# A recommender tower on one core: layer 1 in separate sums of one chunk, own tiles of two blocks in one step, and a new order of the early steps

### What does this kernel compute?

```python
# 512 samples, 40 fields, embeddings of 32
e = stack([tbl_f[ids[:, f]] for f in range(40)], axis=1)        # tables of 1000 to 125000 rows
iidx, jidx = triu_indices(40, k=1)                              # 780 pairs of fields
z = einsum('bpd,pde,bpe->bp', e[:, iidx], W_pairs, e[:, jidx])  # one 32x32 matrix per pair
h = concatenate([z, dense_ctx], axis=1)                         # 780 + 16
h = maximum(h @ W_top1 + b_top1, 0)                             # layer 1: 512 wide
h = maximum(h @ W_top2 + b_top2, 0)                             # 256 wide
y = h @ W_top3
```

### Which lines change?

Each chunk of layer 1 is now a sum of its own: its two halves are placed behind two units from unit 12 on, one behind each unit, two behind units 12, 22, 30, 38, 46 and 49, none behind a unit with a transpose. Before, chunks 2 and 3, and 4 and 5, were summed together in PSUM, and the steps were placed by a list of groups. That gives 20 sums instead of 12 to take out and 16 additions instead of 8 on GpSimd. A layer 1 step or transpose now stands ahead of the burst of its unit. Own tiles of blocks 0 and 1, and of 2 and 3, are made in one unit, as those of later blocks were. The early steps are written out by hand, with other one-hots on ScalarE and the table splits elsewhere. Bursts, groups and layer 1 steps are as many as before.

```diff
-SPLIT_AT = {(0, 1): 1, (1, 2): 2, (2, 6): 3}
+SPLIT_AT = {(0, 3): 1, (1, 1): 2, (2, 7): 3}
 WARM_UP = 11
-ON_ACT = [(0, 2), (0, 4), (0, 7), (1, 0), (1, 3), (1, 6), (2, 0), (2, 3), (2, 5), (2, 7),
-          (3, 1), (3, 3), (3, 5), (3, 7), (3, 9)]
+ON_ACT = [(0, 2), (0, 3), (0, 7), (1, 2), (1, 6), (1, 7), (2, 4), (2, 5),
+          (2, 6), (2, 7), (3, 0), (3, 2), (3, 3), (3, 5), (3, 9)]
...
-OWN_WITH = {4: [], 5: [4, 5], 6: [], 7: [6, 7], 8: [], 9: [8, 9]}
-TURNED = [k for k in range(NK) if len(OWN_WITH.get(k, [])) == 2]
+OWN_WITH = {k: [k - 1, k] if k % 2 else [] for k in range(NK)}
+TURNED = [k for k in range(NK) if OWN_WITH[k]]
...
-        for own in OWN_WITH.get(k, [k]):
+        for own in OWN_WITH[k]:
...
-XT_AFTER = {3: 3, 4: 5, 5: 6, 6: 10, 7: 10, 8: 14, 9: 14}
-HOT_BEFORE = {("transpose", 0): [(0, 8)], ("group", 0): [(1, 2)], ("transpose", 1): [(1, 6)], ("group", 1): [(2, 2)],
-              ("group", 2): [(2, 2)], ("transpose", 2): [(2, 4)], ("group", 7): [(3, 2)], ("group", 9): [(3, 2)],
-              ("group", 10): [(3, 3)], ("group", 12): [(3, 3)]}
-EARLY = [((1,), (27, 29, 35, 37, 39, 41, 47, 49)),
-         ((2, 3), (51, 53, 57, 59, 63, 65, 65, 65, 67, 69, 69, 71, 73, 73, 75, 75)),
-         ((4, 5), (83, 85, 89, 89, 91, 91, 91, 91, 93, 93, 95, 95, 97, 97, 99, 99))]
-LATE = [(6, 0), (6, 1), (6, 2), (6, 3)]
+NU = NG // 2
+assert NG == 2 * NU == 2 * NBURST
+EARLY_STEPS = [("hot", 0, 8), ("transpose", 0), ("hot", 1, 8), ("transpose", 1), ("hot", 2, 1), ("unit", 0),
+               ("hot", 2, 4), ("unit", 1), ("hot", 2, 3), ("transpose", 2), ("unit", 2), ("burst", 0), ("burst", 1),
+               ("transpose", 3), ("unit", 3), ("hot", 3, 2), ("unit", 4), ("hot", 3, 2), ("burst", 2), ("hot", 3, 2),
+               ("unit", 5), ("hot", 3, 2), ("burst", 3), ("hot", 3, 2), ("unit", 6), ("burst", 4), ("transpose", 4),
+               ("burst", 5)]
+TRANSPOSE_AT = {10: 5, 17: 6, 23: 7, 31: 8, 39: 9}
+LAYER_1_FROM, LAYER_1_TWICE_AT = 12, (12, 22, 30, 38, 46, 49)
 W1_SPLIT = 2
 W1_LOADS = {6: (1, W1_SPLIT), 7: (W1_SPLIT, NC)}
 MLP_AT = 6
 MLP_LOADS = 2 * 16
-EARLY_MM = [(M1 * e + m, m, c, half, c == chunks[0] and half == 0, c == chunks[-1] and half == 1)
-            for e, (chunks, _) in enumerate(EARLY) for m in range(M1) for c in chunks for half in range(2)]
+EARLY_CHUNKS = range(1, NC - 1)
+EARLY_MM = [(M1 * e + m, m, c, half) for e, c in enumerate(EARLY_CHUNKS) for m in range(M1) for half in range(2)]
 def step_plan():
-    units = []
-    g = 0
-    for k in range(NK):
-        own = len(OWN_WITH.get(k, [k]))
-        units += [(k, list(range(g, g + own)))] if own else []
-        units += [(k, [g + own + 2 * i, g + own + 1 + 2 * i]) for i in range(k)]
-        g += own + 2 * k
-    first = {k: min(g[0] for b, g in units if b == k) for k in range(NK)}
-    early_at = [at for chunks, ats in EARLY for at in ats]
-    assert all(len(ats) == 2 * M1 * len(chunks) for chunks, ats in EARLY)
-    steps = [("transpose", 0), ("group", 0), ("transpose", 1), ("group", 1), ("group", 2), ("group", 3), ("transpose", 2)]
-    bursts = 0
+    steps = []
+    hots = [0] * len(OH_BLOCKS)
+    for what, k, *count in EARLY_STEPS:
+        if what == "hot":
+            steps += [("hot", (k, c)) for c in range(hots[k], hots[k] + count[0])]
+            hots[k] += count[0]
+        else:
+            steps += [("group", 2 * k), ("group", 2 * k + 1)] if what == "unit" else [(what, k)]
+    bursts = len([k for what, k in steps if what == "burst"])
+    begin = len([k for what, k in steps if what == "group"]) // 2
     early = 0
-    for k, groups in units[3:]:
-        steps += [("group", g) for g in groups]
-        g = groups[-1]
-        while 2 * bursts + 1 <= g - 3:
+    for u in range(begin, NU):
+        steps += [("group", 2 * u), ("group", 2 * u + 1)]
+        beside = []
+        if u in TRANSPOSE_AT:
+            beside = [("transpose", TRANSPOSE_AT[u])]
+        elif u >= LAYER_1_FROM:
+            beside = [("layer 1", n) for n in range(early, early + 1 + (u in LAYER_1_TWICE_AT))]
+            early += len(beside)
+        if u < NU - 1:
+            steps += beside
+        while bursts <= u - 2:
             steps.append(("burst", bursts))
             bursts += 1
-        transpose_next = g >= first[k] + XT_AFTER.get(k + 1, NG) - 1 and ("transpose", k + 1) not in steps
-        while early < len(early_at) and early_at[early] <= g:
-            steps.append(("layer 1", early))
-            early += 1
-        if transpose_next and k + 1 < NK:
-            steps.append(("transpose", k + 1))
+    steps += beside
     assert bursts == NBURST - 2
     steps += [("layer 1 short", 0), ("burst", bursts), ("burst", bursts + 1), ("layer 1 short", 1)]
-    steps += [("layer 1 late", n) for n in range(len(LATE))]
-    with_hot = []
-    chunks = [0] * len(OH_BLOCKS)
-    for step in steps:
-        for j, n in HOT_BEFORE.get(step, []):
-            with_hot += [("hot", (j, c)) for c in range(chunks[j], chunks[j] + n)]
-            chunks[j] += n
-        with_hot.append(step)
+    steps += [("layer 1 late", m) for m in range(M1)]
     for j, k in enumerate(OH_BLOCKS):
-        at = with_hot.index(("hot", (j, OH_CHUNKS[j] - 1)))
-        assert at < with_hot.index(("transpose", k)) and (k == 0 or at > with_hot.index(("transpose", k - 1)))
-    assert [k for what, k in with_hot if what == "transpose"] == list(range(NK))
-    assert [j for what, j in with_hot if what == "layer 1"] == list(range(len(EARLY_MM)))
-    return with_hot
+        at = steps.index(("hot", (j, OH_CHUNKS[j] - 1)))
+        assert at < steps.index(("transpose", k)) and (k == 0 or at > steps.index(("transpose", k - 1)))
+    assert [k for what, k in steps if what == "transpose"] == list(range(NK))
+    assert [g for what, g in steps if what == "group"] == list(range(NG))
+    assert [m for what, m in steps if what == "burst"] == list(range(NBURST))
+    assert [n for what, n in steps if what == "layer 1"] == list(range(len(EARLY_MM)))
+    return steps
...
-            unit, _, _, _, first, last = EARLY_MM[k]
-            if first:
+            unit, _, _, half = EARLY_MM[k]
+            if half == 0:
                 assert user is None
                 waits[step] = (blocks, units)
-            user = None if last else "layer 1"
+            user = None if half == 1 else "layer 1"
...
+        kept_in = [h1_more[:, n, :] for n in range(2 * M1)]
+        kept_in += [emb[:, n, :, :].rearrange("p t f -> p (t f)") for n in (2, 3, 0, 1)]
+        kept_in += kept_in[0:M1]
...
-            for n in range((len(EARLY) - 1) * M1):
+            for n in range(len(kept_in)):
                 m = n % M1
                 pool.wait_ge(h1_kept, M1 + n + 1)
                 if n >= M1:
                     pool.wait_ge(h1_joined, n - M1 + 1)
-                nc.gpsimd.tensor_tensor(h1_part[:, m, :], h1_part[:, m, :], h1_more[:, n, :],
+                nc.gpsimd.tensor_tensor(h1_part[:, m, :], h1_part[:, m, :], kept_in[n],
                                         ALU.add).then_inc(h1_joined, 1)
...
-                elif what == "layer 1" and EARLY_MM[k][5]:
+                elif what == "layer 1" and EARLY_MM[k][3] == 1:
                     unit, m = EARLY_MM[k][:2]
                     act.wait_ge(mlp_in, MLP_LOADS)
                     act.wait_ge(h1_early, unit + 1)
                     if unit >= M1:
-                        nc.scalar.activation(h1_more[:, unit - M1, :], ps_x[:, :], ACT.Copy).then_inc(h1_kept, 1)
+                        if unit >= 4 * M1:
+                            act.wait_ge(h1_joined, unit - 4 * M1 + 1)
+                        nc.scalar.activation(kept_in[unit - M1], ps_x[:, :], ACT.Copy).then_inc(h1_kept, 1)
...
-                dve.wait_ge(h1_joined, (len(EARLY) - 2) * M1 + m + 1)
+                dve.wait_ge(h1_joined, len(kept_in) - M1 + m + 1)
...
-                    c, m = LATE[k]
+                    c, m = NC - 1, k
...
-                    unit, m, c, half, first, is_last = EARLY_MM[k]
+                    unit, m, c, half = EARLY_MM[k]
                     cols = slice(half * B // 2, (half + 1) * B // 2)
-                    if first:
+                    if half == 0:
                         pe.wait_ge(moved, SHARED_BANK_WAITS[what, k][0])
...
-                                                start=first, stop=is_last)
-                    if is_last:
+                                                start=half == 0, stop=half == 1)
+                    if half == 1:
                         last.then_inc(h1_early, 1)
```

More of the change, by code:

```diff
@@ L351, in dlrm_tower @@
         h1_more = tbl_oh[:, 0:2 * M1 * B].rearrange("p (m b) -> p m b", m=2 * M1)
+        kept_in = [h1_more[:, n, :] for n in range(2 * M1)]
+        kept_in += [emb[:, n, :, :].rearrange("p t f -> p (t f)") for n in (2, 3, 0, 1)]
+        kept_in += kept_in[0:M1]
+        assert len(kept_in) == (len(EARLY_CHUNKS) - 1) * M1
```

### What did one profiled run look like?

The page is one execution under the profiler, slowest core; times in us unless marked ns, Lnnn a source line. Parts: engine busy times, 40 slices in busy tenths (PEclk is TensorE's granted clock), DMA queues, the critical chain, the costliest instruction groups (busy, mean ns, idle before and its releaser), DMA issues.

```text
span 181.0 us, 4820 instructions
## 1 busy us (share of the span) xinstructions
PE 170.5 (94%) x2134; PEld 56.1 (31%) x2134; DVE 143.8 (79%) x140; ACT 52.4 (29%) x53; POOL 106.0 (59%) x114
## 2 busy tenths in 40 slices
PE   6788898899999999999699999999999999999994
PEld 6433332233322222322122222332222224232362
DVE  1798989985699999999869999798799986781600
ACT  3799895891100201121011111102110011102511
POOL 2787777777777777777777777777940013022000
DMA  5998223230247960421000001010000000000000
GB/s 155 340 406 307 33 86 77 60 125 11 38 143 166 339 231 16 117 72 15 14 15 15 15 15 18 11 18 13 14 0 4 0 0 4 0 4 2 0 4 0
DMA packets 7789, 13.12 MB, mean 73 GB/s; under 512 B 2164, under 2 KB 4728, under 8 KB 7768
## 3 DMA queue, kind: packets, MB, share of 16 engines
q1 hardware_dynamic: 4552, 10.71, 17.5%
q0 software_dynamic: 3072, 1.58, 5.5%
q10 hardware_dynamic: 144, 0.52, 0.8%
HBM read 12.67 MB, written 0.00 MB: 70 GB/s over the span
## 4 chain that ended last, share of the span: by engine, by line
PE 49%; POOL 35%; issue 11%; DMA 3%; DVE 0%
POOL emb L496 35%; PE ps_z L711 16%; PE ps_t L697 15%; PE ps_x L745 8%; PE ps_t L757 4%; DMA idx<-ids 2%; PE ps_t L731 2%; PE ps_t L689 1%; DMA emb<-tbl,idx 1%; PE ps_t L724 1%; PE ps_x L670 1%; PE ps_z L768 1%; DVE prod L625 0%
## 5 line engine op out<-in xcount | busy, mean ns | idle before, releaser
L611 DVE TENSOR_TENSOR prod<-ps_t,xt 128x1024 f32<-128x1024 f32 x100 | 116.8, 1219 | 18.1 <-PE ps_t L697 15.3
L496 POOL DMA_INDIRECT emb<-tbl,idx x96 | 94.8, 987 | 31.8 <-issue 29.0
L697 PE MATMUL ps_t<-xt,w_sb 32*64 32x512 f32 x720 | 53.2, 613 | 0.0
L711 PE MATMUL ps_z<-prod,ones 128*32 128x512 f32 x400 | 53.1, 604 | 0.0
L519 ACT ACTIVATE hot_act<-ids,neg_ramp 128x2048 fp8e4<-128x2048 int16 x15 | 28.9, 1992 | 0.0
L504 POOL TENSOR_TENSOR late_z<-late_z,tbl_oh 128x512 f32<-128x512 f32 x8 | 10.1, 1286 | 26.9 <-ACT tbl_oh L549 26.8
L745 PE MATMUL ps_x<-late_z,late_w 128*32 128x256 f32 x320 | 22.2, 379 | 0.0
L711 PEld LDWEIGHTS ps_z<-prod,ones 128*32 128x32 f32 x400 | 8.0, 108 | 40.4 <-DVE prod L611 23.5
L697 PEld LDWEIGHTS ps_t<-xt,w_sb 32*64 32x64 f32 x720 | 12.4, 129 | 23.2 <-issue 14.2
L571 DVE TENSOR_SCALAR hot_dve<-ids,ramp 128x2048 bf16<-128x2048 int16 x19 | 13.6, 756 | 3.8 <-DMA ids<-ids_oh 3.8
L745 PEld LDWEIGHTS ps_x<-late_z,late_w 128*32 128x32 f32 x320 | 10.4, 110 | 18.4 <-issue 16.2
(11 more groups left out here) (65 smaller groups left out, 85.0 us busy)
## 6 DMA issues: line engine op xcount, KB each, us to landing
ids<-ids_oh SPq DMA_DIRECT2D x3, 512.0 KB, 8.2
emb<-tbl,idx POOLq DMA_INDIRECT x96, 2.4
late_w<-w SPq DMA_DIRECT2D x1, 1280.0 KB, 9.8
tbl_oh<-small_tables SPq DMA_DIRECT2D x2, 512.0 KB, 7.3
w_sb<-w_pairs SPq DMA_DIRECT2D x1, 704.0 KB, 4.1
tbl_oh<-small_tables SPq DMA_DIRECT2D x1, 640.0 KB
w_sb<-w_pairs SPq DMA_DIRECT2D x1, 640.0 KB
w_sb<-w_pairs SPq DMA_DIRECT2D x1, 576.0 KB, 5.2
```

The lines of the kernel that those rows point to most:

```text
L496: nc.gpsimd.indirect_dma_start(emb[:, n % E_RING, t, u * D:(u + 1) * D], None, tables[field], bass.IndirectOffsetOnAxis(ap=idx[:, at:at + ...
L611: nc.vector.tensor_tensor(prod[:, g % PROD_RING, :].rearrange("p (i b) -> p i b", i=2), ps_t[PAIR[g]][:, :].rearrange("p (i b) -> p i b", ...
L697: last = nc.tensor.matmul(o[cols, :], w_sb[s * D:(s + 1) * D, at:at + P // 2], xt[s * D:(s + 1) * D, kk, :], start=True, stop=True)
L711: last = nc.tensor.matmul(ps_z[q * D:(q + 1) * D, :], ones[:, v * D:(v + 1) * D], prod[:, t // 2 % PROD_RING, t % 2 * B:(t % 2 + 1) * B], ...
```

### What were the times without the change?

| | |
|---|---|
| time, median of 3 | 183.48 us |
| the profiled execution: time, span | 182.78 us, 181.0 us |
| granted TensorE clock | 1.00 |
| busy PE, DVE, ACT, POOL | 170.5, 143.8, 52.4, 106.0 us |
| products L611 (VectorE) | 100 of 1219 ns, 116.8 us; 15.3 us idle before them for L697 |
| layer 1 L745 (TensorE) | 320 matmuls, 40 steps |
| one-hot matmuls end, last gather issue | about 47.5 us, about 133 us |

### What happened to the run time?

New time over old: 0.973, so faster.

The changed kernel took 178.09 us (median of four runs, 177.83 to 178.55) against 183.28 us before; the ratio is 0.973 with a 95% interval of 0.968 to 0.978. The span of the profiled execution went from 181.0 to 176.2 us. The granted TensorE clock was 1.00 in both. Ratios compare the executions that were not in the slow state, and medians are over all executions of a kernel.

A forecast was written before the change was run, and what follows sets the result against it. TensorE's work behind block 7's look-ups, landing at 89.9 us, sets the end; before, units run at VectorE's pace. Earlier start 1.5, fewer steps 2.15 and idle time 0.4 us sum to 4.1 us: 179.4 us, range 177.2 to 181.6.

The forecast's parts named there:

- Unit 24 starts 1.5 us earlier, near 91.6: At transpose 7: unit 24 starts after the transpose and one burst, near 91.6 instead of 93.10 us, 1.5 us earlier.
- Five layer 1 steps less behind the start of unit 24, 2.15 us: From unit 24 to the tail: 28 layer 1 steps left instead of 33, 5 x 0.43 = 2.15 us less TensorE work.
- seven such steps ahead of the transpose: Ahead of transpose 7: 7 layer 1 steps in the kernel before, 12 in the changed one.
- Idle time closed by even placing, 0.4 us: From unit 24 to the tail: evenly placed layer 1 steps close 0.4 us of idle time.
- 2.7 us left over: Of 69.9 us from unit 24 to the tail, units and steps make 67.2; 2.7 are transposes, own tiles, idle time.
- The early steps have only to bring TensorE to the landing in time: Ahead of transpose 7: look-ups land at 89.9 us regardless; the start of unit 24 needs TensorE there by 90.0.
- Units 6 to 23 run at VectorE's pace: Ahead of transpose 7: these units follow VectorE and, from the old start, would reach the transpose near 90.4 us.
- the 1 to 2 forecast: Early stretch: own tiles in two steps of 32 matmuls instead of four of 16 save TensorE 1 to 2 us.
- The way to a slower time: Early one-hots: eight chunks ahead of the first product starve VectorE some 5 us; mark passed near 95, end 184.4 us.
- The added work on GpSimd and ScalarE stays off the path: Extra GpSimd adds and ScalarE copies: off the path that sets the time, with the tail unchanged.

### Why was the prediction right, and which term it mis-sized?

Block 7 is the eighth group of four fields; its rows are looked up by DMA, and a transpose on TensorE makes them usable. Unit 23 is the last piece of pair work that does without them, unit 24 the first that needs them, and the tail is all that follows the last unit.

- **The main cause.** TensorE takes its steps in a fixed order, and the look-ups of block 7 land at about 90 us whatever it does before (89.87 us before, 89.99 after; 90.04 to 90.54 in the other traced kernels that waited for them). From the end of the transpose to the tail it had 72.36 us to do (90.63 to 162.99) and now has 67.50 (90.75 to 158.25). The gain of 4.8 us of span is work that moved ahead of that landing, and idle time that was closed behind it. With the transpose put back ahead of unit 23, and the rest of the change kept, the number of layer 1 steps ahead of it too, the kernel took 181.23 us in the median instead of 178.09, part of it by a fall of the granted clock; the one execution at a clock of 1.00 took 179.53 us.
- **Unit 24 starts 1.5 us earlier, near 91.6: right.** It started at 91.74 instead of 93.10, 1.36 us earlier, since the pair matmuls of unit 23 (1.04 us) and one layer 1 step (0.43) now precede the wait; the landing itself was 0.12 us later.
- **Five layer 1 steps less behind the start of unit 24, 2.15 us: held within what the runs resolve.** 33 steps became 28 at 0.43 us. With four steps moved back behind it the ratio was 0.982 instead of 0.973, some 1.6 us for 1.72, and in that run's trace three of the four took 1.30 us more from unit 25 to the tail. The prediction counted seven such steps ahead of the transpose in the kernel before; there are six, and the seventh stands between it and unit 24. The sum isn't touched by that, as this step is part of the 1.36 us above.
- **Idle time closed by even placing, 0.4 us: this term was too small, it is 1.2 us.** The stretch from unit 24 to the tail shrank by 69.89 - 66.51 = 3.38 us, and five steps are only 2.15 of that. The rest is TensorE waiting for VectorE in units that follow one without a layer 1 step. In the kernel before, the chain of waits has four such rows, each right behind a burst:

```profile
101.67 1.00 PE ps_z L711 x8
102.66 1.41 PE ps_t L697 x16
...
133.73 1.00 PE ps_z L711 x8
134.72 1.42 PE ps_t L689 x29
136.14 0.99 PE ps_z L711 x8
137.14 1.26 PE ps_t L697 x16
...
143.34 1.00 PE ps_z L711 x8
144.34 1.41 PE ps_t L697 x16
```

Elsewhere 16 pair matmuls take 1.04 us and the own tiles 1.15, so these rows hold 0.37 + 0.27 + 0.22 + 0.37 = 1.23 us of waiting; in the changed kernel all such rows from unit 24 on take 1.04 and 1.15. With the same 28 steps placed unevenly, so that four more units had none, the same stretch took 1.46 us more, 0.37 us a unit, and the kernel 179.73 us. The step that failed was the size of this term: after the units and the layer 1 steps the prediction had 2.7 us left over and counted all but 0.4 us of it as fixed. Transposes and own tiles are 1.4 us of it; the rest was idle time, hidden inside rows of busy matmuls.

- **The early steps have only to bring TensorE to the landing in time: right.** With the new early steps in the kernel before, the wait for the look-ups grew from 1.66 to 3.43 us and nothing was gained (184.88 us in the median, 182.38 in the one execution at a clock of 1.00). With the old early steps in the changed kernel the time was 179.41 us: TensorE came to the transpose at 91.05 instead of 89.46 and the tail began 0.96 us later. So the new early steps were needed for the last microsecond of the gain.
- **Units 6 to 23 run at VectorE's pace, so that the old early steps would bring TensorE there near 90.4 us: too early by 0.65 us.** That pace, 17 units of 2.44 us from 47.47 us and 1.04 us for unit 23, makes 90.0 us, so the 90.4 isn't its sum either. With the old early steps units 6 to 11 took 13.86 us, less than six times 2.44, and units 12 to 22 took 28.58, more than the 26.8 of that pace: TensorE is busy through all of these 28.58 us and VectorE for 26.68, so from unit 12 on TensorE's own work sets the time. The own tiles saved 1.8 to 1.9 us of TensorE, at the upper end of the 1 to 2 forecast.
- **The way to a slower time didn't come.** It was that VectorE would starve for some 5 us, with all eight chunks of the second one-hot block ahead of the first product. That product did start late, at 22.80 us instead of 17.23, but VectorE made one-hots and table splits meanwhile; its gaps from 12 to 50 us sum to 4.4 us, against 5.8 before.
- **The added work on GpSimd and ScalarE stays off the path: right.** The additions on GpSimd (16 instead of 8) and the copies on ScalarE end in time (in the kernel before GpSimd had issued its last gather by 128.4 us, not at about 133; from then on it is free for them): the tail takes 17.95 us (158.25 to 176.2) after 18.01, and VectorE's wait in it for the late layer 1 matmuls is 5.1 us in both.

Together the earlier start of unit 24, the five steps, the idle time and the tail make 1.36 + 2.15 + 1.23 + 0.06 = 4.8 us of span; the medians differ by 5.2, the two profiled executions by 4.7 (182.78 and 178.07).

The busy shares tell none of this. TensorE is busy for 94% of the span before and after, and in the stretch from unit 24 to the tail 69.89 of 69.89 us before and 66.51 of 66.51 after:

```profile
93.10:162.99 69.89, 69.89 (x930) 20.30 (x930) 61.32 (x53) 7.75 (x13) 35.60 (x36) 1.00 0.05 9
```

(the kernel before: stretch, length, PE, PEld, DVE, ACT and POOL busy, clock, DMA share, GB/s.) The Trainium skill warns of this number in "Perfetto Trace Analysis", section "Identifying the Most-Contended Engine": the busy share of matmuls is no good measure of how near TensorE is to its limit, because matmuls are pipelined. This trace agrees that it is no good measure: the 1.2 us of waiting in the kernel before count as busy in it.

### What carries over to other kernels?

Where an engine runs a fixed list of steps and one of them waits for a transfer that nothing can hasten, ask what stands behind that wait and could stand ahead of it; once the engine is there in time, savings further ahead are only waited away. Then place the optional steps so that each unit costs both engines the same (here 2.47 and 2.44 us): units without one idle the first engine, units with two starve the second, and the loss hides inside busy rows. A sum that is cut in smaller parts can start as soon as its own input is there: twelve layer 1 steps instead of six now stand ahead of the landing, and four of the twelve belong to a chunk that was summed together with a later one before. No run tried that cut alone.

### What did the runs show of the hardware?

A wait of TensorE for a transfer can cost twice. Behind waits of 3.43 us (the new early steps in the kernel before) and 2.75 us (the changed kernel with the transpose of block 7 one unit earlier) the granted clock fell from 1.00 to 0.50, from 2.4 to 1.2 GHz, for about 3 us while TensorE was already busy again, and the first steps behind the wait took 1.64 us more in the former (the pair matmuls, the burst and the layer 1 step 1.65 + 1.86 + 0.60 us instead of 1.04 + 1.00 + 0.43). Behind the 0.66 us of the changed kernel, and the 1.66 us of the kernel before in its profiled execution, it stayed at 1.00. The length of the wait alone doesn't tell which it will be: in the changed kernel with four layer 1 steps moved behind the look-ups the clock fell to 0.50 behind a wait of 1.68 us, 0.02 us longer than one behind which it didn't. Two other executions of that kernel kept a mean clock of 1.00; how long they waited was not traced. The changed kernel kept 1.00 in all four runs.

The Trainium skill has this in "TensorE: Matmul & The Clock Gate", section "HAM oscillation — how this bites in real kernels": a wait for a DMA lets the clock gate throttle TensorE to half its clock, so that the matmuls behind the wait begin cold. The traces agree, with 0.50 behind the waits of 1.68, 2.75 and 3.43 us.
